# Adapters pipelined over batches with weights fetched by index; the first batch's expert rows fetched in the experts' block; one tile mixed per item

## The chip, the cores and the metric

The kernel runs on one core of a Trainium2 chip. The metric is the device time of one execution in microseconds. Five engines take part, each with a queue of its own that is worked off in order: PE (TensorE), DVE (VectorE), ACT (ScalarE), POOL (GpSimd) and SP (SyncE, which here only starts DMAs). They wait for each other by semaphores. A block of the program ends with a barrier of all engines.

## What is computed

The reference is a small network of two layers in float32. x is 4 batches of 512 tokens with 256 features, the context has the same shape.

```python
x = x + _L0_xattn_ref(_layernorm(x), ctx, ctx, ...)   # causal, 16 heads of 64, with biases
x = x + _L0_ffn_ref(_layernorm(x), ...)               # 8 experts, two chosen per token
x = x + _L1_xattn_ref(_layernorm(x), ctx, ctx, ...)   # banded, |i - j| <= 128
x = x + _L1_ffn_ref(_layernorm(x), ...)               # adapters

# _L1_ffn_ref, x normalised, N = 8 adapters
base = x @ W_base + b_base
h = relu(x @ W_enc[n] + b_enc[n])                     # 64 wide, for each n
losses = mean((h @ W_dec[n] + b_dec[n] - x) ** 2)     # per n and batch
adp = connected_idx[argmin(losses, axis=0)]           # one adapter per batch
mid = relu(x @ W_down[adp] + b_down[adp])
return base + mid @ W_up[adp] + b_up[adp]
```

## The kernel before

Tokens lie in 16 tiles of 128, four to a batch (`TPB`); x stays in SBUF as `m.x` from start to end. A matmul of full precision is three matmuls of rounded halves (hi, lo). The stages are blocks that follow each other: first attention (`att0`), normalisation, gates, experts, second attention (`att1`), normalisation (`norm_inputs`, tag `in2`), adapters.

`attention` goes over 32 items, `NP` = 8 to a batch, an item being two heads of one batch. In item n all engines have a fixed order: scores, maximum, exponent, sums, division, transposes, weighted sum, output projection (added to x by DVE at L948, two adds an item). The work for the next batch is hung into items by the position p of the item: `CT_AT` and `UT_AT` name the items in which context and x are transposed, and DVE computes the statistics for the next batch three items earlier. At p = 1 it also makes the statistics of the batch just ended (`after_batch`), which later stages need. The second attention is `returning`: the experts' results lie as rows in DRAM (`made`), and GpSimd fetches two rows per token with indirect DMAs (L693, `slot` holds the row numbers): batch 0's eight fetches at the start of its queue, those of batch b+1 in the items p = 0 and 1 (`GATHER_AT`), two tiles each. DVE mixes them into x (`mix_of`, L960, L965) and makes the statistics (L969), two tiles in each of the items p = 2 and 3 (`MIX_AT`). In its prologue PE makes K for item 0, V for the four tiles (L1075), the transposes of the normalised x (L1111), Q, and then the first scores (L1139).

`experts` handles 23 blocks of 256 rows; SyncE stores each block's result to `made` (L1435), GpSimd fetches the weights of later blocks and waits at the end for the last stores.

`norm_inputs` makes the normalised x of all 16 tiles (L256, split between DVE and GpSimd), PE transposes it, and ScalarE and DVE write halves. Only then does `adapters` begin. It goes over batches. For a batch PE computes four encodes and eight pairs of decodes (L1954); DVE takes the difference to x (`ad_diff`, L1876), ScalarE squares and sums it, one 512-wide piece at a time (L1759). The sum of losses over partitions is a matmul after the next batch's first encode. DVE then chooses (L1796 to L1811), and the chosen weights come as a sum over all eight adapters, weighted by 0 or 1: down on DVE (`add_down`, L1822), up on GpSimd (L1711 to L1716) and for the last batch on DVE (L1833). Biases are added on PE by matmuls with the turned choice (L1992). A batch's base, down and up matmuls stand after the decodes of the next one. Subtractions for the low halves of h are GpSimd's (L1698).

## Time and profile before

| | us |
|---|---|
| median of 3 runs | 1542.12 |
| lowest and highest | 1539.80, 1543.09 |
| profiled execution, device time | 1541.94 |
| its span in the trace | 1540.2 |

| stage | from | to |
|---|---|---|
| first attention | 0 | 471.8 |
| normalisation and gates | 473.5 | 515.6 |
| experts | 516.5 | 887.8 |
| second attention | 895.5 | 1390.7 |
| normalisation of all x | 1391.9 | 1404.9 |
| adapters | 1405.7 | 1540.2 |

| engine | busy us | share of the span |
|---|---|---|
| PE | 1307.3 | 85% |
| DVE | 1036.1 | 67% |
| ACT | 821.1 | 53% |
| POOL | 458.4 | 30% |

Starts and lengths of instructions are read from the timeline, in microseconds from the span's start. The table of stretches gives the busy time of each engine between two moments; its column PEclk is the clock granted to TensorE as a share of full speed (2.4 GHz, the lower level being 1.2 GHz). In a timeline's row the bracket at the end is the idle time of the engine just before, and what ended it; POOLq is its own queue.

### The profile page before, as it was taken

Reading aid. Unit: us, or ns where it says so; the run is one execution under the profiler, and the core shown is the slowest. Engines: PE = TensorE matmul, PEld = TensorE weight load, DVE = VectorE, ACT = ScalarE, POOL = GpSimd, SP = SyncE. Lnnn points to the kernel's source line nnn. Section 1 sums busy time; section 2 is a strip of 40 time slices with the busy share of each in tenths; the row PEclk is TensorE's granted clock in tenths of the full one; section 3 lists DMA queues with packets and bytes.
Section 4 is the critical chain, followed back from the end, with each engine's and each line's share of the span. In section 5 each row is a group of like instructions: output and inputs, shape, how many; then the busy total and the mean of one; then the engine's idle time right before and its main releaser. Section 6 shows DMA issues by size and latency. Waiting matters only on the chain. (4 is left out here: it accounts for less than half of the span.)

```text
span 1540.2 us, 26065 instructions
## 1 busy us (share of the span) xinstructions
PE 1307.3 (85%) x8947; PEld 1068.2 (69%) x8947; DVE 1036.1 (67%) x2769; ACT 821.1 (53%) x1992; POOL 458.4 (30%) x568
## 2 busy tenths in 40 slices
PE   5899999999996039889999937799899899995886
PEld 4677777777776028789999925578678677763554
DVE  4687787787774314445555437877877877787776
ACT  4456666666662115556666524356456556655663
POOL 2633223223231430012222127423223222222352
PEclk9999999999996559999999969799999999998787
DMA  6440000000003134545566232000000000002000
GB/s 140 115 141 1 1 15 1 1 2 1 2 1 117 52 102 152 205 169 212 212 216 216 106 103 64 6 1 15 15 1 15 15 1 1 1 2 62 8 21 28
DMA packets 60666, 97.86 MB, mean 64 GB/s; under 512 B 27037, under 2 KB 50490, under 8 KB 54554
## 3 DMA queue, kind: packets, MB, share of 16 engines
q1 hardware_dynamic: 48634, 53.62, 11.3%
q0 software_dynamic: 8112, 41.91, 7.7%
q8 instruction: 74, 1.21, 0.3%
q10 hardware_dynamic: 3792, 0.67, 0.3%
q14 instruction: 54, 0.44, 0.1%
HBM read 83.86 MB, written 19.45 MB: 67 GB/s over the span
## 5 line engine op out<-in xcount | busy, mean ns | idle before, releaser
L670 POOL TENSOR_TENSOR att_probs<-att_probs,att_rsum 128x384 f32<-128x384 f32 x320 | 217.1, 700 | 584.7 <-DVE att_rsum L919 584.0
L769 ACT ACTIVATE att_probs<-att_s,att_negmax 128x256 f32<-128x256 f32 (+3 forms) x512 | 264.8, 527 | 183.4 <-DVE att_negmax L914 183.3
L1154 PE MATMUL att_ring<-ident,att_probs 128*128 128x128 f32 x1280 | 177.9, 281 | 26.4 <-DVE att_pT L938 10.0
L1594 PE MATMUL ex_y<-g_w,ex_a 128*128 128x256 f32 x736 | 190.6, 382 | 0.0
L1154 PEld LDWEIGHTS att_ring<-ident,att_probs 128*128 128x128 f32 x1280 | 137.8, 142 | 69.6 <-issue 40.3
L1496 ACT ACTIVATE ex_a<-ex_h,g_small 128x256 f32<-128x256 f32 x184 | 87.4, 475 | 179.7 <-PE ex_h L1581 177.8
L1532 DVE TENSOR_TENSOR ex_w_lo<-g_w,ex_w_hi 128x512 fp32r<-128x512 f32 x92 | 101.7, 1108 | 101.7 <-ACT ex_w_hi L1488 98.1
L1171 PE MATMUL att_ring<-att_pT,att_v 128*64 128x256 f32 (+1 forms) x1536 | 154.2, 350 | 0.0
L781 ACT ACTIVATE att_pT<-att_ring 128x512 f32<-128x512 f32 (+1 forms) x192 | 98.2, 555 | 87.5 <-PE att_ring L1154 87.5
L1581 PE MATMUL ex_h<-ex_t_hi,ex_w_hi 128*128 128x256 f32 x368 | 136.8, 372 | 2.3 <-DVE ex_t_lo L1526 2.3
L1594 PEld LDWEIGHTS ex_y<-g_w,ex_a 128*128 128x128 f32 x736 | 128.1, 192 | 10.3
L914 DVE CUSTOM_DVE_ANT_0 att_s<-att_s,causal_mask 128x512 f32<-128x512 f32 (+3 forms) x256 | 118.9, 516 | 12.6 <-PE att_s L1139 11.4
L914 DVE CUSTOM_DVE_ANT_0 att_s<-att_s,banded_mask 128x256 f32<-128x256 f32 (+1 forms) x256 | 118.7, 515 | 12.4 <-PE att_s L1139 12.3
L1171 PEld LDWEIGHTS att_ring<-att_pT,att_v 128*64 128x64 f32 x1536 | 98.8, 138 | 39.9 <-issue 1.3
L1488 ACT ACTIVATE ex_w_hi<-g_w 128x512 fp32r<-128x512 f32 x92 | 108.3, 1180 | 9.6 <-PEq L64 9.6
L938 DVE COPY att_pT<-att_ring 128x384 f32<-128x384 f32 (+2 forms) x192 | 105.2, 574 | 2.9 <-PE att_ring L1154 2.9
L1581 PE MATMUL ex_h<-ex_t_lo,ex_w_hi 128*128 128x256 f32 x368 | 105.1, 286 | 0.0
L1581 PE MATMUL ex_h<-ex_t_hi,ex_w_lo 128*128 128x256 f32 x368 | 104.9, 285 | 0.0
L1199 PE MATMUL att_ring<-att_wo_hi,att_z_hi 128*128 128x256 f32 x256 | 80.8, 316 | 27.5 <-DVE att_pT L938 24.4
L769 ACT ACTIVATION_READ_ACCUMULATOR att_probs<-att_s,att_negmax 128x1 f32 x512 | 103.8, 203 | 0.0
L1139 PE MATMUL att_s<-att_k_hi,att_q_hi 64*128 64x256 f32 (+3 forms) x512 | 96.0, 371 | 6.1 <-ACT att_probs L769 3.0
L948 DVE TENSOR_TENSOR x_sb<-x_sb,att_ring 128x512 f32<-128x512 f32 x128 | 82.1, 679 | 2.6 <-PE att_ring L1199 2.5
(305 smaller groups left out, 3072.9 us busy)
## 6 DMA issues: line engine op xcount, KB each, us to landing
g_w<-in_L_ffn_fc_w SPq DMA_DIRECT2D x16, 1024.0 KB, 5.6
ex_rows<-sent_rows SPq DMA_DIRECT2D x23, 256.0 KB, 5.9
made_rows<-ex_y SPq DMA_DIRECT2D x23, 256.0 KB, 2.4
x_sb<-in_x SPq DMA_DIRECT2D x4, 512.0 KB, 6.0
out<-x_sb SPq DMA_DIRECT2D x4, 512.0 KB, 2.9
sent_rows<-in_x SPq DMA_DIRECT2D x1, 1792.0 KB, 24.5
c_rows<-in_ctx SPq DMA_DIRECT2D x3, 512.0 KB, 6.1
g_small<-small_rows SPq DMA_DIRECT2D x8, 134.0 KB, 5.8
```

The lines of the kernel that those rows point to most:

```text
L670: pool.tensor_tensor(prob_tile(j, h), prob_tile(j, h), rsum[:, j, h:h + 1].to_broadcast([P, width[j]]), ALU.mult).then_inc(pool_norm_ready, 1)
L769: act.activation(prob_tile(j, h), s_ps[i % 2][:, h, 0:width[j]], ACT.Exp, bias=negmax[:, j, h:h + 1], accum_out=sums[:, j, h:h + 1], scale ...
L781: act.activation(turned_into(q), turned_from(n, q), ACT.Copy).then_inc(pT_act_ready, 1)
L914: dve.tensor_tensor_reduce(tile, tile, mask[:, mask_at[j]:mask_at[j] + width[j]], -1.0, 3.0e38, ALU.add, ALU.min, accum_out=negmax[:, j, h ...
L938: dve.tensor_copy(turned_into(q), turned_from(n, q)).then_inc(pT_dve_ready, 1)
L1139: last = pe.matmul(s_ps[i % 2][:, h, 0:width[j]], q[at, n % 2, P * j:P * j + P], k[at, n % 2, cols], start=(s == 0), stop=(s == 2))
L1154: last = pe.transpose(bank_of("T", n, q)[:, P * s:P * s + P], prob_tile(j, h)[:, P * t:P * t + P], m.ident[:, :])
L1171: last = pe.matmul(bank_of("Z", n)[DH * h:DH * h + DH, 2 * P * g + c0:2 * P * g + c1], v[:, t, DH * (head + h):DH * (head + h) + DH], pT[: ...
L1488: act.activation(w1_hi[:, j % 2, :, 2 * c:2 * c + 2, :], raw1[:, j % 2, :, 2 * c:2 * c + 2, :], ACT.Copy).then_inc(w1_hi_ready, 1)
L1532: dve.tensor_tensor(w1_lo[:, j % 2, :, 2 * c:2 * c + 2, :], raw1[:, j % 2, :, 2 * c:2 * c + 2, :], as_f32(w1_hi[:, j % 2, :, 2 * c:2 * c + ...
L1581: last = pe.matmul(h_ps[n % 4][:, 0:BLOCK], w[:, j % 2, k, s, :], t[:, j % 2, k, :], start=(k == 0 and i == 0), stop=(k == KD - 1 and i == 2))
L1594: last = pe.matmul(y_ps[j % 2][:, i, :], a_sb[:, n % RING, cols], raw2[:, j % 2, s, :], start=(s == 0 and i == 0), stop=(s == NF - 1), ski ...
```

## The change

- A class `Returned` holds the tile `back` and its semaphores, made before the experts and alive until the second attention ends. The experts' GpSimd program issues batch 0's eight fetches after it has seen the last stores. In the second attention it fetches one tile (two DMAs) at a time: tile 0 of batch 1 in the prologue, tile p + 1 of the next batch in the items p = 0 to 2, and tile 0 of the batch after at p = 7.
- The mix of a tile is done in each of the items p = 0 to 3, and the aggregate of the statistics at p = 3. `after_batch` goes to p = 6 (`AFTER_AT`); in the first attention the next batch's statistics go from p = 1 to p = 0 (`STATISTICS_AT`).
- In the second attention's prologue V comes after Q.
- The normalisation block before the adapters is gone. `adapters` normalises itself, batch 0 on DVE and the others on GpSimd, and PE's transposes, encodes and decodes share a ring of five PSUM banks. The encodes of batch b+1 stand between the last decodes of b, and sum of losses, base and down of b-1 between decodes of b. The rounding of the weights goes to ScalarE. Its squares cover 1024 elements in one instruction.
- Choosing takes 6 small steps; the adapter's number gives row numbers (`rows4`), and GpSimd fetches the chosen weights and biases with five indirect DMAs. Biases are added to x on GpSimd (`bias_of`). The sums over eight adapters and the bias matmuls are gone.

```diff
+class Returned:
+    def __init__(self, sb, sem, made):
+        self.rows, self.made = sb("back", [P, 2, TPB, D], F32), made
+        self.gathered = [sem(f"gathered{t}") for t in range(TPB)]
+    def gather(self, pool, m, b, t):
+        tile = TPB * b + t
+        for choice in range(2):
+            pool.indirect_dma_start(self.rows[:, choice, t, :], None, self.made,
+                                    bass.IndirectOffsetOnAxis(ap=m.slot[:, choice, tile:tile + 1], axis=0)) \
+                .then_inc(self.gathered[t], 16)
...
-    GATHER_AT, MIX_AT = (0, 1), (2, 3)
+    STATISTICS_AT, AFTER_AT = 0, NP - 2
...
-            jobs += [("K", 0)] + [("V", unit) for unit in range(TPB)] + [("UT", 0, 0), ("UT", 0, 1), ("Q", 0)]
+            jobs += [("K", 0), ("UT", 0, 0), ("UT", 0, 1), ("Q", 0)] + [("V", unit) for unit in range(TPB)]
...
+                def gather(b, t):
+                    pool.wait_ge(x_mixed, TPB * (b - 1) + t + 1)
+                    back.gather(pool, m, b, t)
                 if first:
                     make_constants(pool, m, const_step, const_ready)
                     pool.wait_ge(const_ready, 1)
+                root_of(0)
                 if returning:
-                    gather(0, range(TPB))
-                root_of(0)
+                    gather(1, 0)
...
-                    if returning and b + 1 < B and p in GATHER_AT:
-                        gather(b + 1, range(2 * GATHER_AT.index(p), 2 * GATHER_AT.index(p) + 2))
+                    if returning and b + 1 < B and p + 1 < TPB:
+                        gather(b + 1, p + 1)
+                    elif returning and b + 2 < B and p == NP - 1:
+                        gather(b + 2, 0)
...
+                def mix_of(b, t):
+                    tile = TPB * b + t
+                    row = m.x[:, tile, :]
+                    back.wait(dve, b, t)
+                    dve.scalar_tensor_tensor(row, back.rows[:, 0, t, :], m.weight[:, 0, tile:tile + 1], row,
+                                             ALU.mult, ALU.add).then_inc(x_half, 1)
+                    dve.wait_ge(x_half, tile + 1)
+                    dve.scalar_tensor_tensor(row, back.rows[:, 1, t, :], m.weight[:, 1, tile:tile + 1], row,
+                                             ALU.mult, ALU.add).then_inc(x_mixed, 1)
+                    dve.wait_ge(x_mixed, tile + 1)
+                    chain.inc(dve.bn_stats(m.bn[:, tile, :], row))
...
-                    if p == 1 and b >= 1:
+                    if p == AFTER_AT and b >= 1:
                         after_batch(b - 1)
                     if b + 1 < B:
                         if returning:
-                            if p in MIX_AT:
-                                g = MIX_AT.index(p)
-                                mix_of(b + 1, range(2 * g, 2 * g + 2))
+                            if p < TPB:
+                                mix_of(b + 1, p)
+                                if p == TPB - 1:
...
-                        elif p == UT_AT[0] - 3:
+                        elif p == STATISTICS_AT:
...
                 if returning:
                     k_of(0)
-                    for unit in range(TPB):
-                        v_of(unit)
                 ut_of(0, 0)
                 ut_of(0, 1)
                 if not returning:
                     k_of(0)
                 q_of(0)
+                if returning:
+                    for unit in range(TPB):
...
                 pool.wait_ge(y_stored[1], 16 * (NBLOCK // 2))
+                for t in range(TPB):
+                    back.gather(pool, m, 0, t)
...
+                def u_of(b):
+                    ge(pool, ut_done, 2 * (b - 1))
+                    for t in range(TPB):
+                        tile = TPB * b + t
+                        pool.tensor_scalar(u[:, b % 2, t, :], m.x[:, tile, :], m.mv[:, tile, 0:1], col["rstd"][:, tile:tile + 1],
+                                           ALU.subtract, ALU.mult).then_inc(u_ready, 1)
...
+                def fetch(b):
+                    pool.wait_ge(chosen, b + 1)
+                    at = lambda i, n=P: bass.IndirectOffsetOnAxis(ap=rows4[0:n, i:i + 1], axis=0)
+                    ge(pool, sd_ready, b)
+                    for k in range(KD):
+                        pool.indirect_dma_start(sel_down[:, k, :], None, down_dram, at(k)).then_inc(down_fetched, 16)
+                    ge(pool, mid_hi_ready, b)
+                    pool.indirect_dma_start(sel_bd[:, :], None, b_down_dram, at(2, HD)).then_inc(bd_fetched, 16)
+                    ge(pool, su_ready, b)
+                    pool.indirect_dma_start(sel_up[:, :], None, up_dram, at(2, HD)).then_inc(up_fetched, 16)
+                    ge(pool, row_ready, b)
+                    pool.indirect_dma_start(sel_bu[:, :], None, b_up_dram, at(3)).then_inc(bu_fetched, 16)
+                def bias_of(b):
+                    pool.wait_ge(bu_fetched, 16 * (b + 1))
+                    if b == 0:
+                        pool.wait_ge(w.base_loaded, 32)
+                    ge(pool, biased, TPB * b)
+                    pool.tensor_tensor(out_row[:, :], sel_bu[:, :], w.base_row[:, :], ALU.add).then_inc(row_ready, 1)
+                    pool.wait_ge(row_ready, b + 1)
+                    for t in range(TPB * b, TPB * b + TPB):
+                        pool.tensor_tensor(m.x[:, t, :], m.x[:, t, :], out_row[:, :], ALU.add).then_inc(biased, 1)
...
                 for b in range(B + 1):
...
+                    if b + 1 < B:
+                        u_of(b + 1)
+                    if b >= 1:
+                        fetch(b - 1)
+                    for ch in range(NC):
+                        if b + 1 < B:
+                            h_lo_of(b + 1, ch)
+                        if b >= 1 and ch == 1:
+                            bias_of(b - 1)
...
+                for b in range(B):
+                    for i in range(PAIRS):
+                        difference(b, i)
+                        if b >= 1 and i == 2:
+                            choose(b - 1)
+                        if b + 1 < B and i in (3, 4):
+                            ut_of(b + 1, i - 3)
+                        if b >= 1 and i == 4:
+                            halves_down(b - 1)
+                        if b >= 1 and i == 5:
+                            halves_up(b - 1)
                     if b >= 1:
-                        choose(b - 1)
...
+                pe.transpose(s_ps[:, 0:nr], w.vec_rows[:, :], m.ident[0:nr, 0:nr]).then_inc(rows_turned, 1)
+                for ch in range(NC):
+                    encode(0, ch)
+                for b in range(B):
+                    more = b + 1 < B
+                    for i in range(PAIRS):
+                        decode(b, i)
+                        if b >= 1 and i == 1:
+                            sum_losses(b - 1)
+                        if more and i in (2, 3):
+                            ut_of(b + 1, i - 2)
+                        if b >= 1 and i in (3, 4):
+                            base_of(b - 1, i - 3)
+                        if more and i >= 4:
+                            encode(b + 1, i - 4)
+                        if b >= 1 and i == 5:
+                            down_of(b - 1)
                     if b >= 1:
...
+                        up_of(b - 1)
+                base_of(B - 1, 0)
+                base_of(B - 1, 1)
+                sum_losses(B - 1)
+                down_of(B - 1)
+                up_of(B - 1)
```

The order of instructions shows it in three places. On POOL, at the end of the experts' block and the start of the second attention (the branches are the blocks' ends, `L63 ISA` clears semaphores, `att_back` and `back` receive the fetched rows), it was, before:

```order
L1469 DMA g_w<-in_L_ffn_fc_w,g_owner 128x2048
L1421 UNCONDITIONAL_BRANCH
L63 ISA x2
L644 UNCONDITIONAL_BRANCH
L693 DMA att_back<-made_rows,slot 128x256 x8
L676 TENSOR_TENSOR att_r<-att_veps,consts 128x4
L670 TENSOR_TENSOR att_probs<-att_probs,att_rsum 128x384 x2
```

and in the change:

```order
L1489 DMA g_w<-in_L_ffn_fc_w,g_owner 128x2048
L170 DMA back<-made_rows,slot 128x256 x8
L1441 UNCONDITIONAL_BRANCH
L63 ISA x2
L663 UNCONDITIONAL_BRANCH
L695 TENSOR_TENSOR att_r<-att_veps,consts 128x4
L170 DMA back<-made_rows,slot 128x256 x2
L689 TENSOR_TENSOR att_probs<-att_probs,att_rsum 128x384 x2
```

The eight fetches now stand ahead of the branch and of what follows it, and the first two of batch 1 come after `att_r`.

On PE, in the second attention's prologue (`cT` is the context and gives V, `ident` rows are the transposes of x, `att_uT` rows are Q, `att_s` the scores), before:

```order
L1075 MATMUL att_ring<-att_w_hi,cT_hi 128x512
L1075 MATMUL att_ring<-att_w_lo,cT_hi 128x512
L1075 MATMUL att_ring<-att_w_hi,cT_lo 128x512
L1111 MATMUL att_ring<-ident,causal_mask 128x128 x8
L1075 MATMUL att_ring<-att_uT_hi,att_w_hi 128x512
L1075 MATMUL att_ring<-att_uT_lo,att_w_hi 128x512
L1075 MATMUL att_ring<-att_uT_hi,att_w_lo 128x512
L1075 MATMUL att_ring<-att_uT_hi,att_w_hi 128x512
L1075 MATMUL att_ring<-att_uT_lo,att_w_hi 128x512
L1075 MATMUL att_ring<-att_uT_hi,att_w_lo 128x512
L1139 MATMUL att_s<-att_k_hi,att_q_hi 128x256 x2
```

In the change, at the same place:

```order
L1094 MATMUL att_ring<-cT_hi,att_w_lo 128x512
L1130 MATMUL att_ring<-ident,causal_mask 128x128 x8
L1094 MATMUL att_ring<-att_uT_hi,att_w_hi 128x512
L1094 MATMUL att_ring<-att_uT_lo,att_w_hi 128x512
L1094 MATMUL att_ring<-att_uT_hi,att_w_lo 128x512
L1094 MATMUL att_ring<-att_uT_hi,att_w_hi 128x512
L1094 MATMUL att_ring<-att_uT_lo,att_w_hi 128x512
L1094 MATMUL att_ring<-att_uT_hi,att_w_lo 128x512
L1094 MATMUL att_ring<-att_w_hi,cT_hi 128x512
L1094 MATMUL att_ring<-att_w_lo,cT_hi 128x512
L1094 MATMUL att_ring<-att_w_hi,cT_lo 128x512
```

The V matmuls, 24 of them, went from ahead of the transposes to behind Q; the first scores follow the last of them.

On POOL, in the middle of the adapters (`ad_h_lo` are the subtractions, `ad_sel_up` and `ad_term` the sum over adapters, `ad_u` the normalisation), before:

```order
L1698 TENSOR_TENSOR ad_h_lo<-ad_h,ad_h_hi 128x512 x4
L1711 TENSOR_TENSOR ad_sel_up<-ad_up,ad_pick_row 64x256
L1714 TENSOR_TENSOR ad_term<-ad_up,ad_pick_row 64x256
L1716 TENSOR_TENSOR ad_sel_up<-ad_sel_up,ad_term 64x256
L1714 TENSOR_TENSOR ad_term<-ad_up,ad_pick_row 64x256
L1716 TENSOR_TENSOR ad_sel_up<-ad_sel_up,ad_term 64x256
L1714 TENSOR_TENSOR ad_term<-ad_up,ad_pick_row 64x256
L1716 TENSOR_TENSOR ad_sel_up<-ad_sel_up,ad_term 64x256
L1714 TENSOR_TENSOR ad_term<-ad_up,ad_pick_row 64x256
```

and in the change, one batch's round:

```order
L1748 TENSOR_SCALAR ad_u<-x_sb,mv,ad_rstd 128x256 x4
L1765 DMA ad_sel_down<-in_L_ffn_W_down,ad_rows 128x64 x2
L1767 DMA ad_sel_bd<-in_L_ffn_b_down,ad_rows 64x1
L1769 DMA ad_sel_up<-in_L_ffn_W_up,ad_rows 64x256
L1771 DMA ad_sel_bu<-in_L_ffn_b_up,ad_rows 128x256
L1756 TENSOR_TENSOR ad_h_lo<-ad_h,ad_h_hi 128x512 x2
L1779 TENSOR_TENSOR ad_out_row<-ad_sel_bu,ad_base_row 128x256
L1782 TENSOR_TENSOR x_sb<-x_sb,ad_out_row 128x256 x4
L1756 TENSOR_TENSOR ad_h_lo<-ad_h,ad_h_hi 128x512 x2
L1765 DMA ad_sel_down<-in_L_ffn_W_down,ad_rows 128x64 x2
```

In place of fifteen small sums per batch stand four normalisations, five fetches and five additions; the subtractions are split around the additions.

## Rows read from the trace of the kernel before

**Rows 1.** Stretches (from:to length; busy PE, PEld, DVE, ACT, POOL; clock; DMA, GB/s): attentions, adapters.

```profile
0.00:471.80 471.80, 430.58 (x3200) 338.94 (x3200) 355.29 (x1080) 276.82 (x759) 155.04 (x238) 0.99 0.14 34
...
895.50:1390.70 495.20, 435.45 (x3168) 344.18 (x3168) 380.13 (x1167) 267.12 (x751) 161.78 (x175) 0.94 0.06 18
...
1391.90:1540.20 148.30, 108.68 (x534) 76.07 (x534) 109.63 (x227) 80.72 (x189) 56.69 (x67) 0.80 0.12 31
```

**Rows 2.** Timeline (start, us, engine, line) around the experts' end; last row: DMA issues, landing.

```profile
885.65 0.36 SPq L1435 DMA_DIRECT2D made_rows<-ex_y  x1
...
895.49 0.82 SPq L621 DMA_DIRECT2D att_stage<-in_L_xattn_Wk  x2
...
896.14 0.95 POOL L693 DMA_INDIRECT att_back<-made_rows,slot  x1 [34.36 <-POOLq L64]
...
897.39 0.95 POOL L693 DMA_INDIRECT att_back<-made_rows,slot  x1 [0.30 <-issue]
...
att_back<-made_rows,slot POOLq DMA_INDIRECT x16, 2.7
```

**Rows 3.** Timeline of DVE and PE in the second attention's prologue.

```profile
908.46 1.67 DVE L960 SCALAR_TENSOR_TENSOR x_sb<-att_back,weight,x_sb 128x256 f32<-128x256 f32 x4
...
908.59 0.79 PE L1075 MATMUL att_ring<-att_w_hi,cT_hi 128*128 128x512 f32 x1 [3.82 <-DVE att_w_lo L852]
...
913.72 0.39 PE L1075 MATMUL att_ring<-att_w_hi,cT_hi 128*128 128x512 f32 x1
...
916.29 0.40 PE L1075 MATMUL att_ring<-att_w_hi,cT_lo 128*128 128x512 f32 x1
...
924.72 0.39 PE L1139 MATMUL att_s<-att_k_hi,att_q_hi 64*128 64x256 f32 x2 [1.41 <-DVE att_q_lo L894]
```

**Rows 4.** Timeline of PE and table of stretches (as Rows 1), items of batch 1.

```profile
1113.75 0.40 PE L1199 MATMUL att_ring<-att_wo_hi,att_z_hi 128*128 128x256 f32 x1 [2.87 <-DVE att_pT L938]
...
1088.00:1102.50 14.50, 12.24 (x82) 9.81 (x79) 11.05 (x35) 7.56 (x22) 2.05 (x3) 0.88 0.01 2
...
1102.50:1117.60 15.10, 12.23 (x91) 9.62 (x90) 11.62 (x39) 7.46 (x22) 4.27 (x5) 0.91 0.01 1
```

**Rows 5.** Timeline of DVE in the first attention: statistics and the items' adds.

```profile
147.63 1.28 DVE L948 TENSOR_TENSOR x_sb<-x_sb,att_ring 128x512 f32<-128x512 f32 x2
...
160.73 1.28 DVE L948 TENSOR_TENSOR x_sb<-x_sb,att_ring 128x512 f32<-128x512 f32 x2
...
170.72 1.39 DVE L223 BATCH_NORM_STATS2 bn<-x_sb 128x6 f32<-128x256 f32 x4
...
189.56 1.28 DVE L948 TENSOR_TENSOR x_sb<-x_sb,att_ring 128x512 f32<-128x512 f32 x2
```

**Rows 6.** Adapters: stretch, DVE's timeline, groups of GpSimd (mean ns), DMA landing.

```profile
1461.00:1491.00 30.00, 23.77 (x121) 16.48 (x120) 22.39 (x44) 18.05 (x43) 15.18 (x19) 0.83 0.06 18
...
1416.67 1.41 DVE L1876 SCALAR_TENSOR_TENSOR ad_diff<-ad_r,ad_vec,uT 128x512 f32<-128x512 f32 x2 [4.90 <-PE ad_r L1954]
...
1430.88 0.18 DVE L1796 TENSOR_REDUCE ad_v_sum<-ad_s 128x8 f32<-128x16 f32 x1 [1.26 <-PE ad_s L1917]
...
1431.95 1.13 DVE L1801 TENSOR_SCALAR ad_v_best<-ad_falling,ad_c_first 128x8 f32<-128x8 f32 x1
...
1521.17 0.17 DVE L1796 TENSOR_REDUCE ad_v_sum<-ad_s 128x8 f32<-128x16 f32 x1
...
1522.23 0.23 DVE L1801 TENSOR_SCALAR ad_v_best<-ad_falling,ad_c_first 128x8 f32<-128x8 f32 x1
...
L1698 POOL TENSOR_TENSOR ad_h_lo<-ad_h,ad_h_hi 128x512 fp32r<-128x512 f32 x16 | 20.7, 1292 | 51.2 <-ACT ad_h_hi L1748 50.8
...
L256 POOL TENSOR_SCALAR in_u<-x_sb,mv,in_r 128x256 f32<-128x256 f32 x4 | 5.3, 1316 | 14.6 <-DVE in_t L330 14.3
...
L685 POOL TENSOR_TENSOR x_sb<-x_sb,bo 128x256 f32<-128x256 f32 x16 | 11.6, 763 | 0.0
...
ad_enc<-in_L_ffn_W_enc SPq DMA_DIRECT2D x2, 256.0 KB, 3.7
```

701 lines of the change are left out of this document (350 added, 351 removed).

## Prediction

> **What bounds the kernel now.** I read the two long attentions first. In the first, PE is busy 430.58 of 471.80 us, and in the second, 435.45 of 495.20 [rows 1]; DVE is next with 355.29 and 380.13. So there an edit is worth what it gives PE: work of another engine counts only where PE waits for it, and a moved matmul counts only where PE would otherwise have been idle. In the last stretch, adapters with the normalisation ahead of them, no engine fills the 148.30 us: PE has 108.68 and DVE 109.63, at a mean clock of 0.80 of full speed [rows 1]. That stretch is bound by the order of its steps. The chain that ended last reaches back only into it, so the seams before it were read from the timelines. The experts are not altered inside, only at their end. The profiled run took 1541.94 us, 0.18 below the median of 1542.12; the terms are counted against it, and 0.18 is added at the end.
>
> **End of the experts.** The eight fetches of batch 0's rows move from the start of the second attention to a place before the barrier that ends the experts' block. They need the last stored block, so they can't start earlier than its landing. Before, the last store is issued at 885.65, and the first instructions of the attention start at 895.49, on SyncE and ScalarE together; GpSimd's first fetch is at 896.14, the second 1.25 later [rows 2]. Eight of them are 8 x 1.25 = 10.0 us. They hid: the first mix that reads the rows starts at 908.46, right behind the weights' split [rows 3], and the last fetch is issued at 896.14 + 7 x 1.25 = 904.9. Now all engines wait for GpSimd at the barrier, so the weights' loads, the K projection and all that follows slide by the issue time: +10.0. The upper bound adds the landing of a fetch, 2.7 [rows 2], if the block's end should also wait for the data: +13. The lower bound comes from the 9.84 us between 885.65 and 895.49. The store's transfer covers some 2 of them; about 7.7 are filled by nothing that the profile shows. If these belong to another engine and run beside GpSimd, only 10.0 - 7.7 = 2.3 is left. I take 10.0, since every engine starts at the same moment and GpSimd is the one that waits for the landed block. Nothing is gained at the start of the attention in exchange.
>
> **Prologue of the second attention.** The V projections of four tiles (24 matmuls) ran on PE from 908.59 to 916.69 [rows 3]. That is just the time in which DVE mixed the rows and made the statistics from 908.46 on, so they cost nothing. Now they stand between Q and the first scores, and the shadow stays empty. The last eleven steps took (916.29 - 913.72) / 11 = 0.234 us a matmul at the full clock, so 24 x 0.234 = 5.6; at the first ones' pace, (913.72 - 908.59) / 12 = 0.43, they would be 10.3. PE comes out of an idle stretch, as it did at 908.59, so the first few will be slow (+1.5), and ScalarE's and DVE's work on Q, some 1.4 us before the scores at 924.72, is now covered (-1.4). That gives +5.7, and I take +5. The bounds are +3.5 and +9.
>
> **Items of the second attention.** Before, two tiles are mixed in each of two items. Behind the second of these PE sat idle for 2.87 us, until 1113.75 [rows 4]. The gap's price is more than itself: in 1088.0 to 1102.5 the granted clock is 0.88 and in 1102.5 to 1117.6 it is 0.91, 14.5 x 0.12 + 15.1 x 0.09 = 3.1 us for batch 1. Mixed one tile an item, the sum of DVE's work is equal; each piece is some 1.3 us (1.9 with the aggregate), so PE's gaps halve. If they leave the clock up, batch 1 gains 3.1; batch 2, whose clock is lower for half as long, about 1.5, and batch 0 about 1.2. The moved statistics of a finished batch keep their price. Fetching one tile an item instead of two costs GpSimd nothing that PE waits for, as GpSimd is busy 161.78 of 495.20 [rows 1]. Sum -6, from -8 (with some idle time won too) to -2 (the smaller gaps also lower the clock).
>
> **Items of the first attention.** Where a batch ends, two sets of statistics fell into one item. The adds of items are 13.10 apart (147.63 to 160.73), but the next two need 28.83 (160.73 to 189.56) against 26.20 [rows 5]: +2.63, twice in the kernel. One set is 1.39 us [rows 5] and its aggregate. DVE's spare time in an item is 13.1 x (1 - 355.29/471.80) = 3.2 us, which holds one set but not two. Now the sets stand six items apart. The gain is at most 2 x 2.63 = 5.3; I take -4, and 0 as the other bound.
>
> **Adapters.** The separate normalisation block goes. Before, the block and its loads begin at 1391.92, and the first difference is at 1416.67 [rows 6], 24.8 us in. Now the first encode waits for the encoder's weights (landing 3.7 us after their issue [rows 6], then rounded and split, some 8 us in) and for batch 0's transposes alone. The first difference came 9 us behind the first encode; with the transposes' copies on ScalarE ahead of it I put it some 19 us in: -5.6. Then three rounds were (1521.17 - 1430.88) / 3 = 30.1 us each [rows 6]. In a round PE was busy 23.77 us at a clock of 0.83 [rows 6]. It loses the bias matmuls and gains the transposes, so it stays near 24. GpSimd gets 4 normalisations (1.32), 5 fetches (1.25), 4 subtractions (1.29) and 5 additions (0.76) [rows 6 and 2]: 5.3 + 6.3 + 5.2 + 3.8 = 20.6, with the fetches waiting for the choice and the additions for their landing. Following the four queues I get 26 to 28 us a round, as the choice of batch b hangs between two decodes of b+1 and the normalisation, fetches and subtractions of GpSimd lie in a row. From first difference to last sum of losses: before 1521.17 - 1416.67 = 104.5; now 22 + 28 + 28 + 21 = 99, so -5.5. In the tail, the sums over eight adapters on DVE (some 6 us) become a fetch of 1.25 and its landing, but the biases are added on GpSimd behind five fetches: 5 x 1.25 + 2.7 + 5 x 0.76 = 13 after the choice, which is late: +1.5. Together -9.6; I take -9.5. The lower bound is PE's pace, 18 + 24 + 24 + 20 = 86: -18.5 - 5.6 + 1.5, some -22. The upper bound is no gain in the rounds and a collision in each: +2. A step of the choice at 1431.95 took 1.13 us beside a subtraction on GpSimd and 0.23 where GpSimd was quiet, at 1522.23 [rows 6]. This price, 0.9 to 1.0 a meeting, is known here.
>
> The Trainium skill speaks against this part: "SBUF — State Buffer", under "Door 1: The DMA port swizzle", says that a DVE instruction with two SBUF inputs or in a two-port mode and a GpSimd one that reads SBUF shut each other out, whoever starts second waiting for the whole of the first. The trace agrees with it at 1431.95 by its 1.13 against 0.23.
>
> **The sum.** +10.0 + 5 - 6 - 4 - 9.5 = -4.5, so 1541.94 - 4.5 + 0.18 = 1537.6.
>
> **The rivals.** (A) The unexplained 7.7 us at the experts' end cover the fetches. For it: the gap's owner isn't shown, and the other seams of this kernel are far shorter (below 3 us). Against: the same gap should then hold the barrier whatever GpSimd does before it. The first term is +2.3, and the time 1529.9. (B) Slower: GpSimd becomes the bound of the adapters. It must normalise batch b+2, then wait for the choice of b, issue five fetches, and only then give PE the subtracted halves of b+2. It decides from the point where the first of these comes later than PE's last decode of b+1. Then each round is the choice's wait (about 11) plus 6.3 + 5.3 + 5.2 + 3.8, about 31 us, as now, and collisions of 1 us add up to 3 in the stage. The adapters give -5.6 + 0.9 x 3 + 3 + 1.5, some +1.6, and the time is 1548.7. For it: GpSimd is the engine with the longest list and its order is fixed. Against: the halves are double buffered by batch, so they are needed only a round later. (C) The smaller gaps lower the clock as much as the large ones, and the statistics find no spare time: the change of items does nothing, and 10 + 5 - 9.5 gives 1547.6. (D) The adapters run at PE's pace, -22 instead of -9.5: 1525.1. For it: the ring lets PE go ahead of DVE. Against: PE waited for DVE's differences and the choice in every round before.
>
> **How the numbers follow.** Chances: forecast 0.43, A 0.20, B 0.15, C 0.12, D 0.10. 0.2% of the time, 3.1 us, is about what a measurement of this kernel can tell from no change, so "same" reaches from 1539.0 to 1545.2. Half of the forecast's own spread (1532 to 1543) lies below that; with A and D it is 0.22 + 0.20 + 0.10 = 0.52 faster. Same gets 0.18 from the forecast and 0.03 from C, 0.21. The rest of the forecast (0.03), B and the rest of C are slower: 0.27. The range takes in A, D and B: 1524 to 1550.
>
> **What would show it.** Right: the second attention's first instruction near 895.5 + 10 - 4, eight fetches ahead of it; 24 matmuls between Q and scores; no clock below 0.95 in the items of batches 1 and 2; rounds of 27 us in the adapters, with a last addition near 132 us from their start. Wrong: fetches that end while the seam stays at 895; rounds of 30 us with PE waiting for GpSimd's halves; or items whose low clock stayed. The prediction fails as a whole if the seam and the prologue cost less than 8 us together, or if the adapters gain over 15.

## The result, and the profile after

| | before | after |
|---|---|---|
| median, 4 runs each | 1542.61 us | 1555.36 us |
| profiled execution | 1541.94 us | 1556.14 us |
| its span | 1540.2 us | 1554.4 us |

The changed kernel takes 1.0083 of the time before (95%: 1.0064 to 1.0101). It is slower by 12.8 us, where 4.5 us less was forecast. The two profiled executions differ by 14.2 us in span. The budget below splits this difference at the same events in both traces. The gap at the end of the experts is counted from the end of the store's issue, the last add to x from the start of the last item's two adds, and the last sum of losses is PE's.

| stretch | before | after | moved | forecast |
|---|---|---|---|---|
| start to the last store of the experts | 886.01 | 884.05 | -2.0 | -4 |
| to the first load of the second attention | 9.48 | 19.93 | +10.4 | +10 |
| to its first scores | 29.23 | 35.61 | +6.4 | +5 |
| to its last add to x | 462.68 | 466.01 | +3.3 | -6 |
| to the first difference of the adapters | 29.27 | 25.93 | -3.3 | -5.6 |
| to the last sum of losses | 103.79 | 101.98 | -1.8 | -5.5 |
| to the end | 19.74 | 20.89 | +1.2 | +1.5 |
| sum | 1540.2 | 1554.4 | +14.2 | -4.6 |

The table of stretches of the changed kernel, with the columns of [rows 1]: first attention, second attention, adapters with their normalisation.

```profile
0.00:470.10 470.10, 428.54 (x3200) 338.82 (x3200) 354.18 (x1080) 276.74 (x759) 154.53 (x238) 0.99 0.14 35
904.00:1408.90 504.90, 437.29 (x3168) 344.37 (x3168) 383.81 (x1167) 267.16 (x751) 154.31 (x167) 0.93 0.05 16
1410.40:1554.40 144.00, 100.66 (x497) 71.22 (x497) 74.87 (x141) 71.33 (x123) 73.31 (x76) 0.78 0.12 33
```

In the last line DVE lost 34.8 of its 109.63 us and PE 8.0 of 108.68, but the stretch is only 4.3 us shorter than in [rows 1]. In the second, PE has the same number of matmuls and takes 1.8 us longer for them, and it is idle for 67.6 us instead of 59.8.

The end of the experts, SyncE's queue and then GpSimd's in the timeline of after (answers to [rows 2]):

```profile
883.69 0.36 SPq L1455 DMA_DIRECT2D made_rows<-ex_y  x1
903.98 0.82 SPq L640 DMA_DIRECT2D att_stage<-in_L_xattn_Wk  x2
...
886.00 0.95 POOL L170 DMA_INDIRECT back<-made_rows,slot  x1 [26.18 <-DMA made_rows<-ex_y]
887.26 0.95 POOL L170 DMA_INDIRECT back<-made_rows,slot  x1 [0.30 <-issue]
...
894.76 0.94 POOL L170 DMA_INDIRECT back<-made_rows,slot  x1 [0.30 <-issue]
```

GpSimd sees the store landed at 886.00, 2.3 us after its issue. It issues eight fetches until 895.70, and the attention starts another 8.3 us later. The store had landed long before, so these 8.3 us are not its transfer. In the kernel before, with the same 2.3 us for the landing, 895.49 - 885.65 - 2.3 = 7.5 us stood there. So the gap was not filled by the fetches: it stands behind them.

The prologue of the second attention, PE in after (answers to [rows 3]): the first and the last matmul of V, then the first scores.

```profile
932.94 0.63 PE L1094 MATMUL att_ring<-att_w_hi,cT_hi 128*128 128x512 f32 x1
...
939.26 0.40 PE L1094 MATMUL att_ring<-att_w_hi,cT_lo 128*128 128x512 f32 x1
939.59 0.39 PE L1158 MATMUL att_s<-att_k_hi,att_q_hi 64*128 64x256 f32 x2
```

V takes 939.59 - 932.94 = 6.65 us here, with nothing else running on PE, and the 1.41 us wait ahead of the scores [rows 3] is gone. That makes 5.2 of the 6.4. The rest stands ahead of V: PE had been idle for 12.52 us when the transposes of x began at 925.68, and from there to Q it is 4.6 us where it had been 3.7; and the mixes of batch 0, now made tile by tile, together with what stands around them take 0.5 us more up to the transposes.

The table of stretches for single items of after (answers to [rows 4]): two items of batch 1 in which one tile is mixed, the item right behind the four with a mix, the item with the statistics of the batch before, and three of the last items of the attention, with the moved statistics in the second of them.

```profile
1073.20:1087.30 14.10, 12.96 (x99) 10.27 (x99) 11.36 (x38) 8.05 (x23) 5.20 (x6) 1.00 0.07 20
1087.30:1101.50 14.20, 13.07 (x100) 10.34 (x99) 11.46 (x38) 8.05 (x23) 5.20 (x6) 1.00 0.07 20
...
1130.00:1145.70 15.70, 14.49 (x100) 11.40 (x99) 11.45 (x41) 8.15 (x23) 3.22 (x4) 0.90 0.00 1
1159.60:1174.80 15.20, 13.52 (x104) 10.76 (x103) 12.50 (x44) 8.43 (x24) 3.22 (x4) 1.00 0.01 2
...
1363.50:1375.30 11.80, 11.54 (x93) 9.10 (x92) 9.99 (x35) 7.34 (x22) 3.22 (x4) 1.00 0.00 0
1375.30:1388.90 13.60, 11.66 (x96) 8.97 (x94) 11.71 (x43) 7.35 (x22) 3.22 (x4) 1.00 0.01 2
1388.90:1400.20 11.30, 9.53 (x62) 6.43 (x59) 7.13 (x25) 5.34 (x16) 3.22 (x4) 0.70 0.01 2
```

The item right behind the mixes in the kernel before:

```profile
1115.20:1130.90 15.70, 14.49 (x100) 11.45 (x99) 11.45 (x41) 8.16 (x23) 3.23 (x4) 0.90 0.01 1
```

In the items in which one tile is mixed the clock is now 1.00; it was 0.88 and 0.91 in [rows 4]. But the low clock had reached into the item behind as well, and in batch 1 it is still there, 0.90 in both kernels. And each of the items with a mix lasts 14.1 us (14.7 with the aggregate), where an item without one lasts 12.66. Above this, the four new ones of batch 1 stand 6.2 us together, and the two dear ones had stood 7.2. With the item behind and the moved statistics, which cost 1.9 us in the old place and 1.8 in the new, batch 1 gains 1.1 us. In batch 2 the four cost 6.1 where the two had cost 5.6; it gains 0.9 only because the item behind went from 15.64 to 14.14 us, and that item is long in some kernels and short in others that have the same items (e2 below). In the last batch, the statistics of the batch before now stand near the end of the attention: 13.60 and 11.30 us, where the kernel before took 11.78 and 8.72.

The mix in the second item of the second attention, DVE in after:

```profile
970.84 2.18 DVE L977 SCALAR_TENSOR_TENSOR x_sb<-back,weight,x_sb 128x256 f32<-128x256 f32 x1
973.05 0.48 DVE L980 SCALAR_TENSOR_TENSOR x_sb<-back,weight,x_sb 128x256 f32<-128x256 f32 x1
```

The two halves of a mix are equal in work, 2.18 and 0.48 us. Beside the first one GpSimd splits the attention's weights, in the row that follows.

```profile
970.38 2.37 POOL L682 TENSOR_TENSOR att_w_lo<-att_stage,att_w_hi 128x1024 fp32r<-128x1024 f32 x1
```

It ends at 972.75, and DVE's half at 973.02. In the kernel before, the mixes stood two items later, behind the split, and each half took 0.47 to 0.49 us. In after the four halves of the first two mixes take 4.2 us and not 1.9. The Trainium skill has the rule that the prediction weighed for the adapters in "SBUF — State Buffer" under "SBUF: two separate sides": a DVE instruction with two SBUF inputs and a GpSimd one that reads SBUF exclude each other, whoever starts first keeping the ports for its whole instruction. These rows agree with it, by 2.18 us against 0.48; it bears on the items as well, where I had not applied it.

PE's waits between the first difference and the last sum of losses, first before, then after (columns: what waited, for what, total us, times, longest):

```profile
PE ad_r L1954 <- DVE ad_diff L1876: 17.6, 20, 2.4
PE ad_r L1907 <- DVE ad_diff L1876: 2.0, 3, 1.0
PE ad_s L1917 <- ACT ad_square L1759: 1.4, 1, 1.4
```

```profile
PE ad_ring L2022 <- POOL ad_u L1748: 5.0, 2, 3.0
PE ad_out L2011 <- DVE ad_mid_lo L1954: 3.8, 3, 2.9
PE ad_ring L2011 <- DVE cT_lo L1895: 3.5, 3, 2.2
PE ad_ring L2052 <- issue: 2.5, 1, 2.5
PE ad_ring L2011 <- DVE ad_sd_lo L1939: 1.8, 1, 1.8
PE ad_ring L2052 <- DVE ad_diff L1913: 1.5, 2, 1.2
PE ad_ring L2022 <- DVE ad_diff L1913: 0.9, 1, 0.9
```

The ring took PE's waits for the differences from 19.6 to 2.4 us. In their place stand waits for GpSimd's normalisation, for the halves of the transposed x, of `mid` and of the chosen weights, which were prepared ahead or not needed before. All of PE's waits sum to 21.0 us before and, with 1.2 us in two smaller groups, to 20.2 after.

The sums of losses of the first three batches, PE in after:

```profile
1454.65 0.39 PE L2063 MATMUL ad_s<-ad_loss,one 128*128 128x8 f32 x2
...
1482.60 0.39 PE L2063 MATMUL ad_s<-ad_loss,one 128*128 128x8 f32 x2
...
1509.15 0.39 PE L2063 MATMUL ad_s<-ad_loss,one 128*128 128x8 f32 x2
```

From the first difference to the first sum it is 23.1 us, then come rounds of 28.0 and 26.6, and the last part, to the sum at 1533.51, takes 24.4.

### The profile page after: what moved, and what is told of

Read it like the earlier page. It is cut to its first block and busy times, and to the rows that moved or that the text cites. A ratio compares the mean times of both kernels' runs of the same rounds, so it can differ in the third digit from the quotient of the medians.

```text
span 1554.4 us, 25746 instructions
## 1 busy us (share of the span) xinstructions
PE 1298.7 (84%) x8910; PEld 1063.2 (68%) x8910; DVE 1004.1 (65%) x2683; ACT 811.7 (52%) x1926; POOL 474.6 (31%) x577
```

## The experiments

"After" is the changed kernel, and each experiment is one edit of it unless another base is named. Intervals are those of the ratio to the kernel before. The spans and stretches are from each one's profiled execution.

**e1, the fetches back at the start of the second attention.**

```diff
+                if returning:
+                    for t in range(TPB):
+                        back.gather(pool, m, 0, t)
...
                 pool.wait_ge(y_stored[1], 16 * (NBLOCK // 2))
-                for t in range(TPB):
-                    back.gather(pool, m, 0, t)
```

> The changed kernel with one thing undone: the first batch's eight fetches stand again at the start of GpSimd's queue in the second attention. My theory: ahead of the barrier they delay every engine by their issue time, 8 x 1.25 = 10 us, so without them there the time falls by 10.0 to 10.5 us, to about 1545, and the empty stretch between the last store and the attention's first load falls from 20.3 to about 9.9 us. Rival: the stretch that nothing fills at the end of the experts covers most of it, then the time falls by 2 to 3 us, to about 1552.5, and the stretch to 18.

Measured: 1545.41 us, 1.0012 (1.0002 to 1.0021), 10.0 less than after. The gap between store and load is 9.48 again, as before (the expectation counts it from the start of the store's issue, 0.36 more). SyncE in e1:

```profile
883.61 0.36 SPq L1458 DMA_DIRECT2D made_rows<-ex_y  x1
893.45 0.82 SPq L640 DMA_DIRECT2D att_stage<-in_L_xattn_Wk  x2
```

The fetches cost what their issues last, and nothing covers them. Rival A falls.

**e12, four of the eight fetches ahead of the barrier.** The loops of e1 over `range(TPB // 2)` and the rest.

```diff
+                if returning:
+                    for t in range(TPB // 2, TPB):
+                        back.gather(pool, m, 0, t)
...
-                for t in range(TPB):
+                for t in range(TPB // 2):
                     back.gather(pool, m, 0, t)
```

> The changed kernel with four of the eight fetches ahead of the barrier and four at the start of the attention. Theory: each costs its 1.25 us there, so the seam is 9.5 + 5.2 = 14.7 to 15 us and the time 1550.3. Rival: it is one lump that any fetch ahead of the barrier brings (the way into the barrier made longer); then the seam stays near 20 and the time at 1555.

Measured: 1548.63 us, 1.0044 (1.0025 to 1.0064), 1.7 less than expected; the gap is 14.60. So 0, 4 and 8 fetches give 9.48, 14.60 and 19.93: 1.28 and 1.33 us each, the first close to the 1.25 of their issue. GpSimd in e12:

```profile
886.54 0.94 POOL L170 DMA_INDIRECT back<-made_rows,slot  x1 [26.19 <-DMA made_rows<-ex_y]
...
890.29 0.94 POOL L170 DMA_INDIRECT back<-made_rows,slot  x1 [0.30 <-issue]
899.83 0.94 POOL L170 DMA_INDIRECT back<-made_rows,slot  x1 [8.59 <-POOLq L64]
```

8.59 us pass on GpSimd between its last instruction of the one block and its first of the next; SyncE's first load is at 899.18, 7.95 after that last instruction. The price grows in step with what stands ahead of it, so the gap begins where GpSimd is done.

**e7, e1 with the wait for the last stores on SyncE.**

```diff
                 store(NBLOCK - 1)
+                sp.wait_ge(y_stored[0], 16 * ((NBLOCK + 1) // 2))
+                sp.wait_ge(y_stored[1], 16 * (NBLOCK // 2))
...
-                pool.wait_ge(y_stored[0], 16 * ((NBLOCK + 1) // 2))
-                pool.wait_ge(y_stored[1], 16 * (NBLOCK // 2))
```

> The first experiment's kernel (fetches in the attention) with the wait for the experts' last stores moved from GpSimd to SyncE, so that GpSimd reaches the barrier early. Theory A: the 7.7 us without any work behind the landing are GpSimd's own way from its last wait into the barrier; then the stretch between last store and first load falls from 9.5 us to about 3, and the time from 1545.4 to about 1539. Theory B: they belong to the landing of the store or to the barrier itself; then nothing changes, 1545.4.

Measured: 1539.10 us, 0.9974 (0.9963 to 0.9985), 6.3 less than e1. SyncE and GpSimd in e7:

```profile
881.83 0.36 SPq L1458 DMA_DIRECT2D made_rows<-ex_y  x1
885.32 0.82 SPq L640 DMA_DIRECT2D att_stage<-in_L_xattn_Wk  x2
...
885.98 0.95 POOL L170 DMA_INDIRECT back<-made_rows,slot  x1 [28.01 <-POOLq L64]
```

The gap is 3.13 us, of which the landing of the store is some 2.0 (2.3 from the start of its issue). The barrier still orders the fetches behind the landed block.

**e11, the same edit in the kernel before.**

> The kernel before with this alone: the wait for the experts' last stores moved from GpSimd to SyncE. Theory: GpSimd needs some 7 us from its last wait to the barrier, which is hidden if it gets there early; the seam falls from 9.5 to 3.1 us and the time by 6.3, to about 1537. Rival: this held only with the changed kernel's longer block; then no change.

Measured: 1534.59 us, 0.9950 (0.9935 to 0.9965), 7.2 less than the kernel before measured beside it (1541.75). The gap fell from 9.48 to 3.13. So 6.3 of the 7.7 us that nothing filled were GpSimd's: it needed them on its way from its wait to the barrier when it came last. What it does in this time the trace doesn't show.

**e2, V ahead of Q again.**

```diff
-            jobs += [("K", 0), ("UT", 0, 0), ("UT", 0, 1), ("Q", 0)] + [("V", unit) for unit in range(TPB)]
+            jobs += [("K", 0)] + [("V", unit) for unit in range(TPB)] + [("UT", 0, 0), ("UT", 0, 1), ("Q", 0)]
```

> The changed kernel with the order of the prologue undone: V for four tiles stands before the transposes of x again, on PE and ScalarE. Theory: V is hidden there behind DVE's mixing and costs about 6.4 us behind Q, so the time falls by 6 to 6.5, to about 1549, and the first scores come 29.2 us after the first load and not 35.6. Rival: the second attention's early items are bound by GpSimd's splitting of weights, which starts at the same place in either order, and get back what the prologue gains: then the fall is under 2 us.

Measured: 1547.34 us, 1.0025 (1.0012 to 1.0037), 8.0 less than after. The first scores come 29.80 us after the first load instead of 35.61, so the order of V is worth 5.8. The other 2 us lie in the items. In the profiled run these were 5.3 us shorter, in three places where the clock was higher (an early item of batch 0, 18.75 instead of 20.59; the one behind the mixes of batch 1, 14.13 instead of 15.68; the last full one, 8.73 instead of 11.27). e9 and e10 below, with V early too, have the first two of these short, and e8 does not. Whether V's place has a part in it stays open, and I count 5.8 for it.

**e3, `after_batch` back at p = 1.**

```diff
-    STATISTICS_AT, AFTER_AT = 0, NP - 2
+    STATISTICS_AT, AFTER_AT = 0, 1
```

> The changed kernel with the statistics of a finished batch back at position 1 (the next batch's statistics of the first attention stay at position 0, so no two sets meet in one item). Theory: at position 6 the last of these sets falls into item 30, where PE has less to do and DVE is the bound, in both attentions; back at 1 the first attention is shorter by 1.3 us and the second by 2.5, so the time falls by about 3.8, to 1551.5. Rival: a set costs its time wherever it stands, then nothing changes (within 0.5 us).

Measured: 1558.19 us, 1.0094 (1.0077 to 1.0111), 2.8 more than after; 3.8 less was expected. Two items of batch 1 in e3:

```profile
1087.50:1103.40 15.90, 12.91 (x97) 10.29 (x97) 13.10 (x44) 8.04 (x23) 5.17 (x6) 0.97 0.06 18
1103.40:1119.00 15.60, 14.46 (x101) 11.41 (x100) 11.43 (x36) 8.15 (x23) 5.21 (x6) 0.92 0.06 18
```

The last two items were again 11.78 and 8.71, and the first attention was 0.7 us shorter (1.3 expected). But at p = 1 a mix already stands, and with both pieces in it DVE has 13.10 us of work. PE waits, and its clock is 0.97 in this item and 0.92 in the next, where it had been 1.00. So in the second attention p = 6 is right for the batches that have a successor and wrong only for the last.

**e6, two tiles in each of two items again.**

```diff
-                            if p < TPB:
-                                mix_of(b + 1, p)
+                            if p in (2, 3):
+                                for t in (2 * p - 4, 2 * p - 3):
+                                    mix_of(b + 1, t)
```

> The changed kernel with two tiles mixed in each of the items p = 2 and 3 again, all else as changed. Theory: the long pieces of DVE's work bring back PE gaps of about 3 us and with them the low clock in the items p = 3 and 4, so the second attention is 1 to 3 us longer, and the time about 1557. Rival: one tile an item costs as much as it saves, since each piece costs its full 1.4 us wherever it stands, then the time stays within 0.7 of 1555.4.

Measured: 1555.08 us, 1.0079 (1.0055 to 1.0103), no different from after (-0.3). In batch 0 it gains 2.6, as the mixes stand behind the weights' split. Batches 1 and 2 lose 2.4 and 1.4. Two stretches of e6 in batch 1:

```profile
1100.00:1115.00 15.00, 12.49 (x84) 10.19 (x85) 11.68 (x37) 7.55 (x22) 4.51 (x6) 0.89 0.07 20
1115.00:1132.00 17.00, 13.87 (x93) 11.02 (x92) 12.42 (x41) 7.55 (x22) 4.26 (x5) 0.82 0.00 1
```

The low clock is back. So the mechanism of the forecast is there, but in batch 0 the new places give back most of what they win in the others. This run moved the mixes and paired them at once, so it doesn't separate the meeting with GpSimd from the place as such.

**e5, the new adapters in the kernel before.** All of `adapters` and `Adapters` as in after, and nothing else:

```diff
-            norm_inputs(nc, m, "in2", lambda sp: w.load(sp, a), *uT, uT32=uT32)
-            adapters(nc, m, uT32, *uT, w, out_dram)
+            adapters(nc, m, a, w, out_dram)
```

> The kernel before with the new adapters alone (and without the normalisation block ahead of them); attentions, experts and fetches are as before. Theory from the profile of the changed kernel: the stage is 4.0 us shorter (3.3 to the first difference, 1.8 in the rounds, 1.1 lost in the tail), whatever stands ahead of it, so 1542.8 - 4.0 = 1538.8. Rival, my forecast of the stage: -9.5, so 1533.3. Rival: part of the gain seen is owed to another state of the clock at the stage's start, then it is within 1 us of before.

Measured: 1537.61 us, 0.9971 (0.9957 to 0.9986), 5.8 less than before by the medians, 4.3 by the spans. The stretches are as in after: 25.74, 102.15 and 20.63. So the adapters gain on their own, and about half of what I had given them.

**e4, the last sum of losses ahead of the base.**

```diff
+                sum_losses(B - 1)
...
-                sum_losses(B - 1)
```

> The changed kernel with the last batch's sum of losses put ahead of its base matmuls on PE. Theory: the 24 base matmuls (4.4 us) stand between the last square and the choice in the tail, and would be hidden by the choice and its fetch; the time falls by 4 to 4.5 us, to about 1551. Rival: the tail is bound by the adding of the biases on GpSimd in another way (landing of the last fetch), which comes earlier too, so the same fall; if instead the last batch's up matmuls and additions hold the end, the fall is under 1 us.

Measured: 1552.20 us, 1.0054 (1.0037 to 1.0071), 3.2 less than after. PE around this sum, in after and then in e4:

```profile
1529.13 0.58 PE L2011 MATMUL ad_out<-ad_base_hi,cT_hi 128*128 128x256 f32 x1
...
1533.51 0.29 PE L2063 MATMUL ad_s<-ad_loss,one 128*128 128x8 f32 x2
```

```profile
1529.24 0.59 PE L2063 MATMUL ad_s<-ad_loss,one 128*128 128x8 f32 x2
1529.69 0.56 PE L2011 MATMUL ad_out<-ad_base_hi,cT_hi 128*128 128x256 f32 x1
```

In after the whole base, 4.4 us on PE, stands ahead of the one small matmul on which the choice hangs, though it could have run beside the choice. The end comes 21.26 after the sum instead of 20.89, so of the 4.5 us that the sum comes earlier, counted from the first difference, nearly all stays won: the profiled execution is 3.9 shorter, the median 3.2.

**e8, the corrections together.** e1, e2 and e4, the statistics of the last batch at p = 1, and two edits at the start of the adapters:

```diff
-                    if p == AFTER_AT and b >= 1:
+                    if p == (AFTER_AT if b + 1 < B else 1) and b >= 1:
...
                 ut_of(0, 1)
+                round_w(1)
                 act.wait_ge(vec_ready, 1)
                 h_of(0, 0)
                 h_of(0, 1)
-                round_w(1)
```

ScalarE rounds the decoder's weights ahead of the first relu, and DVE's four steps on the index and the split of the base weights go behind the fifth difference. The reason is in DVE's rows of after:

```profile
1426.48 1.47 DVE L1902 TENSOR_TENSOR ad_dec_lo<-ad_dec,ad_dec_hi 128x1024 fp32r<-128x1024 f32 x1 [7.12 <-ACT ad_dec_hi L1850]
1427.87 1.25 DVE L1982 CAST ad_index_f<-ad_index 128x8 f32<-128x8 int32 x1
1429.15 1.21 DVE L1983 TENSOR_SCALAR ad_negative<-ad_index_f 128x8 f32<-128x8 f32 x1
...
1431.53 2.06 DVE L1913 SCALAR_TENSOR_TENSOR ad_diff<-ad_ring,ad_vec,ad_uT 128x512 f32<-128x512 f32 x3
```

DVE idles 7.12 us for the rounding, and then 3.7 us pass in steps that the differences don't need.

> The changed kernel with fetches back in the attention, V early, the last batch's sum of losses before its base, the finished batch's statistics at position 6 but for the last one at position 1, and in the adapters the decoder's rounding ahead of the first relu and DVE's index steps behind the fifth decode of batch 0. If the parts add up: 1555.4 - 10.0 - 8.0 - 3.2 - 4 - 2.5 = 1527.7, the last two terms read from the profile. If the gain of V early was mostly a chance state of the clock in the last items: about 1532.

Measured: 1530.89 us, 0.9927 (0.9899 to 0.9954), 3.2 above the sum of the parts. The first difference comes after 21.82 us instead of 25.93 (-4.1). The stretch to the last sum of losses is 100.26, where e4 alone had 97.49, so 2.8 of that were given back in the rounds.

**e9, e8 with the waits on SyncE.**

> The combined kernel with the wait for the experts' last stores on SyncE. If what the wait on GpSimd costs (6.3 us in the seam by the run before) is independent of the rest, 1530.9 - 6.3 = 1524.6. Rival: the attention's first items give it back, then above 1528.

Measured: 1522.14 us, 0.9874 (0.9855 to 0.9892), 8.8 less than e8 where 6.3 was expected. The gap is 3.14, 6.3 less; the items of the attention are another 3.7 shorter in the profile, at the higher clock named under e2, and the adapters give 1.9 of this back.

**e10, e9 with GpSimd normalising a round earlier.**

```diff
+                u_of(1)
+                u_of(2)
                 for b in range(B + 1):
-                    if b + 1 < B:
-                        u_of(b + 1)
                     if b >= 1:
                         fetch(b - 1)
...
+                    if b + 3 < B:
+                        u_of(b + 3)
```

> The kernel just above, with GpSimd's normalisation of a batch in the adapters put a whole round earlier (batches 1 and 2 before the first round, batch 3 at the end of it), so that a fetch of chosen weights comes first in a round. Theory: in two rounds PE waits 2 to 3 us for the normalised tiles and the fetch stands 2.6 us behind its choice; the rounds gain 3 to 5 us, to about 1521. Rival: the rounds are bound by the choice's place and the ring of banks; then under 1 us.

Measured: 1517.22 us, 0.9838 (0.9818 to 0.9858), 4.9 less than e9 and the fastest here. PE from the first difference to the last sum of losses, in e9 and then in e10:

```profile
1398.50:1499.97 101.47, 80.03 (x414) 54.85 (x411) 61.27 (x113) 61.98 (x109) 57.95 (x56) 0.85 0.07 19
```

```profile
1399.68:1494.97 95.29, 74.69 (x414) 50.74 (x410) 61.67 (x113) 61.90 (x109) 58.04 (x56) 0.91 0.07 20
```

PE's waits for the normalisation fell from 7.8 to 2.9 us, and others grew: all waits sum to 21.5 and 20.7. What shrank is PE's busy time for the same 414 matmuls, by 5.3 us, at a clock of 0.91 instead of 0.85. Which of the waits had cost the clock is not shown. Against e4, which has the index steps still ahead of this stretch, e10 is 2.2 us shorter in it.

## Why the prediction was wrong

Two terms failed most. The larger is the sum for the items of the second attention, and with it the step "if they leave the clock up, batch 1 gains 3.1"; the other is the adapters' size.

**End of the experts: right.** +10.0 was forecast and +10.4 measured, and e1 gives 10.0 by the medians. The upper bound, with a landing on top, isn't reached. Rival A falls with e1 and e12. Its premise, that the 7.7 us belong to another engine and run beside GpSimd, is refuted by e7 and e11: 6.3 of them are GpSimd's. What I had named as the open question was also the cheapest gain in this kernel, 7 us for two moved lines, and the prediction used it only as a bound.

**Prologue: right in its mechanism, low by 1.4.** +5 taken, +6.4 in the profile, +5.8 between e2 and after. V less the wait that it covers is 5.2, where the prediction's sum had 5.7 and I took 5 for no reason of a row. The slower transposes behind the idle stretch (0.9) and the mixes tile by tile (0.5) were not in the sum.

**Items of the second attention: the step that failed.** -6 was forecast and +3.3 measured, 9.3 of the miss. "If they leave the clock up, batch 1 gains 3.1": in the items with a mix the clock stayed at 1.00, but the gain is 1.1. I had taken the clock's price as something to win on its own, and left out that four items now pay for a mix where two did. DVE's piece of 1.4 us isn't covered in any of them: 14.06 against 12.66, the whole of it. The four pieces come to 6.2 us, and the two dear items, their low clock included, had cost only 7.2. In the item behind, the clock was 0.90 as before, so the sign "no clock below 0.95" failed too. Batch 2 gained 0.9 in place of 1.5.

Two mechanisms were missing altogether. In batch 0 the mixes of the items p = 0 and 1 come beside GpSimd's work, the second of them beside its split of the weights, and are 2.3 us longer for it; batch 0 loses 2.8, and e6 gains 2.6 of it back. And "the moved statistics of a finished batch keep their price" holds for batches 1 and 2 (1.9 us in the old place, 1.8 in the new) and is wrong for the last batch: 13.60 + 11.30 instead of 11.78 + 8.72, +4.4, less the 1.9 saved where they had stood. 2.5 of the 4.4 is the last full item at its clock of 0.70, which e2 and e6, with the same statistics at p = 6, don't have. The result is near rival C's, but not for C's reason alone: the smaller gaps did not lower the clock in their own items.

**Items of the first attention: the separated sets were right, two costs left out.** -4 taken, -2.0 measured up to the last store, 1.7 of it in the attention. At the ends of batches 0 and 1 the separation gives 2.0 us each, the 4 of the forecast: for the first, three items in a row take 14.49 + 11.90 + 13.51 = 39.90 us instead of 13.10 + 16.34 + 12.49 = 41.93. Against this stand the last batch, where the set at p = 6 makes 13.41 of 12.07 and only 0.1 comes back where it had stood, and some 0.9 us more up to the second item's add (77.70 instead of 76.78), where the first set moved from p = 1 to p = 0. The table of items in the code has one place for all batches, and the last batch has no following one whose work would be in the way at p = 1.

**Adapters: right in sign, sized at more than double.** -9.5 forecast, -4.0 in the profile, -4.3 in the spans of e5 and -5.8 in its medians. Of the first difference (-5.6, measured -3.3) the loading and splitting of the decoder's weights and the index steps were left out; e8 shows 4.1 us there. In the rounds (-5.5, measured -1.8) the step that failed is the last part of "22 + 28 + 28 + 21". The two middle rounds came as followed, 28.0 and 26.6, the first part took 23.1, but the last took 24.4 and not 21, because the whole base stands ahead of the last sum of losses (e4: 4.5 in this stretch, 3.2 by the medians). GpSimd's four normalisations were put at 5.3 us without asking who waits for them. PE does, 5.0 us in after, and in e10, where the normalisation stands earlier, the two middle rounds take 24.3 and 24.2. The tail is as forecast, +1.2 against +1.5, and by its mechanism: from the end of the choice at 1535.17 to the last addition's end at 1548.30 it is 13.1 us, where 13 was worked out. Rival B named the place, GpSimd's list, and it did not become the bound: busy 54.91 of 101.98 us from first difference to last sum, and there is still a gain. Rival D's argument held in part, since the ring removed the waits for differences; but PE's own time of 83.24 did not shrink (82.21 before), and new waits took the place of the old ones.

**The sum.** The misses are 9.3 (items), 5.5 (adapters), 2.0 (first attention), 1.4 (prologue) and 0.4 (seam): 18.6, and -4.5 + 18.6 = +14.1, the measured 14.2 up to rounding. By the medians the difference is 12.8. The gap and the prologue, which the prediction saw coming, cost 16.8 together; all the rest sums to -2.6 where -19.6 had been forecast.

## What to carry to other kernels

Where work is spread over more items to spare the clock, add up the work's own price in every new item as well, and look at what other engines do in just these items. In a pipeline over batches, the last batch has no successor, so what is moved out of the way of a successor only costs there. A gap at a barrier that no row fills is worth one experiment before anything is planned around it: ask which engine comes last, and let another one do its waiting.

## What was not expected of the hardware

- When GpSimd came last to the end of a block, 7.5 to 8.3 us passed from the landing that it waited for, or from its last instruction, to the first instruction of the next block (7.5 in before and e1, 8.3 in after, 7.95 in e12). With SyncE waiting for the same store, e7 and e11 had 3.13 us with its landing in it.
- The clock can give back more than the waits: e10 had the same matmuls as e9, 0.8 us less of waits in sum, and 5.3 us less busy PE, at 0.91 instead of 0.85.
- GpSimd's power over 128x16 elements took 2.89 us at the start of the adapters of after:

```profile
1410.79 2.89 POOL L1785 TENSOR_TENSOR ad_r<-ad_veps,consts 128x16 f32<-128x16 f32 x1 [15.62 <-DVE ad_veps L1964]
```

- The same item can show different clocks in kernels that differ only elsewhere. The item behind the mixes of batch 1 took 15.68 us at 0.90 in after and 14.13 at 1.00 in e2 (14.10 in e9). A difference of this size in such an item alone is therefore not read as an effect.
